# Loads of summed rows earlier in SyncE's order, and no cells for the all-padding block

### What does this kernel compute?

```python
x = x + L0(h)   # two spline convolutions: xw = einsum('ni,kio->nko', h, W); gather xw[src, widx]; segment_sum by dst; / degree
x = x + L1(h)   # out = segment_sum(norm[:, None] * x[src], dst)
x = x + L2(h)   # edge MLP: relu(cat(x[src], x[dst], ef) @ W1 + b1) @ W2, segment_sum, node MLP
x = x + L3(h)   # three times segment_sum(cat(x[dst], x[src], ea) @ W.T + b, dst) and relu, batchnorm between
```

### Which lines change?

Three things. In the sum passes SyncE's load of `AG` for a node step is taken out of the step's first slot and put one to three places earlier, ahead of the count loads of its place; in pass 2 VectorE gets one more wait, on its own earlier step, before it uses these rows. In the last two steps of the other passes the last load of `AG` is put ahead of the table stores of the step before, and in passes 5 and 6 the first three thirds are issued ahead of the wait for the table. The last block, which is all padding, gets no cells: no matmuls, no copies, no store.

```diff
         self.lag = self.units - self.steps + TAIL
         self.zero_from = ROWS_STEP * (self.steps - TAIL)
+        assert nodes <= self.rows - P
 
         self.last_tile = -(-edges // P)
...
 
 
-        t_cell = [dram(f"t_cell{l}", (z.rows * PAIRS, PAIR_W)) for l in range(2)]
+        t_cell = [dram(f"t_cell{l}", ((z.rows - P) * PAIRS, PAIR_W)) for l in range(2)]
         t_gcn = dram("t_gcn", (z.rows, SPLIT_W), BF16)
         t_p = dram("t_p", (z.rows, HID))
...
             def store_cells(ph, k, b):
 
+                if is_step(k * NB + b, z.blocks - 1):
+                    return
                 sp.wait_ge(sem(f"{ph}_xw_act"), 3 * (k * NB + b + 1) + 3)
                 hold(sp)
...
                 n = len(XW[ph])
                 for b in range(n):
-                    sp.wait_ge(sem(f"{ph}_cells_stored{b}"), 16 + 16 * z.steps * len(range(b, NB, n)))
+                    sp.wait_ge(sem(f"{ph}_cells_stored{b}"), 16 + 16 * (z.steps * len(range(b, NB, n)) - (b == (NB - 1) % n)))
                     hold(sp)
 
...
                     store_rows(ph, t["out"], k, X[:, bass.ds(k * NB, NB), :], "out", sem("n7_x_ready"), o + 1)
 
-            def end_phase(n):
+            def end_phase(n, first_loads=None):
 
                 if n == 0:
...
                         sp.dma_start(t_mp[n - 4].rearrange("(b p) c -> p b c", p=P)[:, blocks_in(q), :],
                                      HS[:, blocks_in(q), :]).then_inc(sem("mp_stored"), 16)
+                    if first_loads:
+                        first_loads()
                     sp.wait_ge(sem("mp_stored"), 16 * PARTS * (n - 4))
                     hold(sp)
...
                         for s in range(SLOTS):
                             node(s, k)
-                tail_steps(lambda s, k: node_slot(n, s, k, k, CREDIT_STORE + 16 * (gb + z.groups)))
+                for k in range(z.steps - TAIL, z.steps):
+                    for s in range(SLOTS):
+                        if k < z.steps - 1 and s == SLOTS - SLOTS // 2:
+                            load_sums(n, k + 1, CREDIT_STORE + 16 * (gb + z.groups))
+                        node_slot(n, s, k, k, CREDIT_STORE + 16 * (gb + z.groups) if k == z.steps - TAIL else None)
 
             def load_keys():
...
 
                 def node(s, o, k, half):
-                    landed = None if half is not None else CREDIT_STORE + 16 * (gb + (k + z.gather_lag) * UNIT - 1)
-                    node_slot(n, s, o, k, landed)
-
-                def last_node(s, o, k, half):
-                    node_slot(n, s, o, k, None if half is not None else CREDIT_STORE + 16 * (gb + z.gather_groups))
+                    node_slot(n, s, o, k, None)
+
+                def early_sums(w, i):
+
+                    late = not isinstance(w, int) or w >= 2
+                    k = {0: 2 * w - 4, SLOTS - 2: 2 * w - 3}.get(i) if late else None
+                    if is_step(w, GATHER_PAIRS - 1) and i == PAIR * SLOTS - 4:
+                        k = GATHER_STEPS - TAIL
+                    if k is not None:
+                        load_sums(n, k, CREDIT_STORE + 16 * (gb + (k + z.gather_lag) * UNIT - 1))
+
+                def first_thirds():
+                    for b in range(THIRDS):
+                        load_third(b, b)
 
                 if n == 2:
                     load_keys()
-                end_phase(n)
+                end_phase(n, first_thirds if n in (5, 6) else None)
                 if n in (2, 4):
                     sp.dma_start(HS, table.rearrange("(b p) c -> p b c", p=P)).then_inc(split_in, 16)
                 if n == 2:
                     for h in range(2):
                         sp.wait_ge(counts_out[h], 16 * TILES * (z.build_groups // 2 + 1 - h))
                         hold(sp)
-                for b in range(THIRDS):
-                    load_third(b, b)
+                if n in (2, 4):
+                    first_thirds()
 
                 def pair(w):
                     for i in range(PAIR * SLOTS):
+                        early_sums(w, i)
                         sum_steps(n, node, w, i)
                         next_thirds(w, i)
 
                 sum_pairs(sp, pair)
-                sum_tail(last_node)
+                load_sums(n, GATHER_STEPS - 1, CREDIT_STORE + 16 * (gb + z.gather_groups))
+                sum_tail(node)
                 sp.wait_ge(sem("sums_in"), since(f"n{n + 1}", "sums_in") + 16 * GATHER_STEPS)
                 hold(sp)
...
 
 
-            with sp.Fori(0, z.steps) as k:
+            with sp.Fori(0, z.steps - 1) as k:
                 for b in range(NB):
                     store_cells("n0", k, b)
+            for b in range(NB):
+                store_cells("n0", z.steps - 1, b)
             for n in range(len(passes)):
                 per_route(sp, flag, lambda: (sum_pass if n in sum_passes else fast_pass)(n), lambda: slow_pass(n))
...
             def cells(ph, k, b):
 
+                if is_step(k * NB + b, z.blocks - 1):
+                    return
                 for v in range(5):
                     if v % 2:
...
 
             def cells(ph, k, b):
+                if is_step(k * NB + b, z.blocks - 1):
+                    return
                 free_cells(act, ph, k, b)
                 for v in range(0, 5, 2):
...
 
             def cells(ph, k, b):
+                if is_step(k * NB + b, z.blocks - 1):
+                    return
                 free_cells(dve, ph, k, b)
                 for q in range(1, 5, 2):
...
                 if s == 1:
                     if half is None:
+                        dve.wait_ge(sem("stage0"), since("n3", "stage0") + o)
                         sums_arrived("n3", k)
                         link(v.tensor_reduce(XC[:, :, :], thirds(sums(SPLIT_W)), AX.X, ALU.add))
                         tell("sums_used")
```

### What did one profiled run look like?

The page is one execution under the profiler, slowest core; times in us unless marked ns, Lnnn a source line. Parts: engine busy times, 40 slices in busy tenths (PEclk is TensorE's granted clock), DMA queues, the critical chain, the costliest instruction groups (busy, mean ns, idle before and its releaser), DMA issues. The chain is left out here.

```text
span 11883.9 us, 165512 instructions
## 1 busy us (share of the span) xinstructions
PE 7348.3 (62%) x48623; PEld 6320.8 (53%) x48623; DVE 5166.3 (43%) x11399; ACT 1313.1 (11%) x2925; POOL 8164.1 (69%) x8588
## 2 busy tenths in 40 slices
PE   4566666655666665212147766666665887787787
PEld 2444444444444444111137765565555787787777
DVE  6445555543555555776732233444444223223222
ACT  3301111110000000111100001111111000000000
POOL 0377777757777776777777647777776775775675
PEclk9878888877777787555568887777777998898889
DMA  7746666666666665000048764444443987887888
GB/s 289 265 136 196 205 196 194 202 208 208 221 221 229 233 220 185 1 1 1 1 140 287 277 207 117 121 121 122 121 121 103 311 296 245 295 298 255 289 292 279
DMA packets 965933, 2290.75 MB, mean 193 GB/s; under 512 B 349373, under 2 KB 569374, under 8 KB 843118
## 3 DMA queue, kind: packets, MB, share of 16 engines
q1 hardware_dynamic: 474926, 1435.04, 32.8%
q0 software_dynamic: 327840, 670.27, 20.2%
q10 hardware_dynamic: 162720, 179.43, 5.0%
HBM read 1711.68 MB, written 572.30 MB: 192 GB/s over the span
## 5 line engine op out<-in xcount | busy, mean ns | idle before, releaser
L869 POOL DMA_INDIRECT BIG<-t_cell,IDX x3330 | 3151.6, 946 | 1541.3 <-issue 1534.3
L1056 PE MATMUL PS<-BIG,OH 128*128 128x273 f32 (+3 forms) x12510 | 3094.5, 405 | 1056.0 <-DVE BIG L1885 969.7
L1056 PEld LDWEIGHTS PS<-BIG,OH 128*128 128x128 f32 (+1 forms) x12510 | 2405.3, 222 | 1616.6 <-issue 1184.5
L869 POOL DMA_INDIRECT BIG<-t_mp,IDX x1890 | 1791.3, 948 | 858.9 <-issue 847.9
L1139 PE MATMUL PS<-BIG 128*128 128x192 bf16 x24948 | 2336.7, 254 | 67.2 <-DMA BIG<-counts 64.6
L1139 PEld LDWEIGHTS PS<-BIG 128*128 128x128 bf16 x24948 | 2233.7, 102 | 110.5 <-issue 91.3
L869 POOL DMA_INDIRECT BIG<-t_p,IDX x1665 | 1592.9, 957 | 603.7 <-issue 602.5
L1885 DVE TENSOR_TENSOR BIG<-BIG,PS 128x1280 f32<-128x1280 f32 x666 | 989.2, 1485 | 1482.8 <-DMA BIG<-t_cell,IDX 1482.4
L846 POOL DMA_INDIRECT counts<-BIG x1065 | 1031.1, 968 | 391.9 <-issue 323.6
L1862 DVE TENSOR_TENSOR OH<-REL,PS 128x640 f32<-128x640 f32 (+1 forms) x1503 | 1212.0, 813 | 137.7 <-PE PS L1056 47.0
L1090 PE MATMUL PS<-BIG 128*128 128x128 f32 x3330 | 642.7, 361 | 789.3 <-DVE BIG L1892 780.1
(11 more groups left out here) (217 smaller groups left out, 5041.7 us busy)
## 6 DMA issues: line engine op xcount, KB each, us to landing
BIG<-counts SPq DMA_DIRECT2D x756, 1056.0 KB
t_cell<-BIG SPq DMA_DIRECT2D x198, 1280.0 KB, 5.4
counts<-BIG SPq DMA_DIRECT2D x37, 5400.0 KB
BIG<-in_dst_row ACTq DMA_DIRECT2D x333, 240.0 KB
BIG<-t_cell,IDX POOLq DMA_INDIRECT x3330
BIG<-t_mp,IDX POOLq DMA_INDIRECT x1890
BIG<-in_ef ACTq DMA_DIRECT2D x333, 80.0 KB
BIG<-t_p,IDX POOLq DMA_INDIRECT x1665
```

What stands on the lines that cost most here:

```text
L869: nc.gpsimd.indirect_dma_start(to[:, j, :], None, table, bass.IndirectOffsetOnAxis(ap=IDX[:, at, column:column + 1], axis=0)).then_inc(gat ...
L1056: last = nc.tensor.matmul(WIN[:, 0:out_w], hot[:, j * P:(j + 1) * P], src[:, j, :], start=False, stop=(c == CHUNKS - 1 and j == CT - 1))
```

### How fast was the old version?

| | |
|---|---|
| time, median of 3 runs | 11894.57 us (11887.56 to 11897.29) |
| the profiled execution, span | 11883.9 us |
| PE busy | 7348.3 us (62%) |
| POOL busy | 8164.1 us (69%) |
| DVE busy | 5166.3 us (43%) |
| DMA, mean over the span | 193 GB/s |
| `AG<-acc` to landing in passes 4 to 6 (36 loads, median) | 7.9 us |
| `t_cell<-BIG` to landing (198 stores of 1,280 KB, median) | 5.4 us |

### What was predicted before the run?

It took GpSimd's back-to-back gathers to pace passes 4 to 6, TensorE's stalls counting only as lag. Gains of 90, 70 and 29 us sum to 189, giving 11,706; it predicted 11,710 us, range 11,640 to 11,800.

### Did it help?

Run time went down by 2.3%.

The changed kernel took 11632.17 us (median, 11627.66 to 11643.32) beside 11895.93 us of the kernel before on the same chip: 263.8 us less, a ratio of 0.9773 with a 95% interval of 0.975 to 0.9796. The profiled execution's span went from 11883.9 to 11625.9 us.

The account below looks back on a forecast made before the run.

Parts of the forecast that it names:

- the mechanism: Sum passes: issuing nearly all `AG` loads two or three places earlier removes nearly all of 376 us of TensorE stalls.
- What paces the passes: Passes 4 to 6: GpSimd's 630 back-to-back gathers take 786 us and pace the pass; TensorE's stalls count only as lag.
- The lag that stays: Pass 4's end: of 51 us lag some 20 must stay; 30 us gained on each of passes 4 to 6.
- about 7 us a step: Passes 4 to 6: TensorE's stall at a node step's transposes, against 11 us in pass 2.
- Pass 2: Some 60 us of GpSimd's waiting for TensorE's buffers goes, and part of the lag too: 70 us.
- The rest: Three pass ends 5 us each, padding block about 5.4 in each of two tables, last step 3: together 29 us.
- The two doubts: 48 early loads might hold SyncE, some 4 us each, up to 190 us lost; DMA might limit the gain.
- The sum of 189 us: Whole kernel: total gain, from 90 in passes 4 to 6, 70 in pass 2 and 29 for the rest.

### Why the mechanism held and the size fell short

**Main cause.** In the four passes that only sum gathered rows (2, 4, 5 and 6), TensorE stalled at nearly each node step until VectorE had summed accumulator rows (`AG`) whose load SyncE had issued too late: 376.4 us in all, 26.3 us after the change. What this cost was mostly lag, the time from GpSimd's last gather of a pass to TensorE's sum of the last chunk (five gathers): 65.7, 51.2, 51.3 and 52.7 us in the four passes, 13.2, 6.8, 6.3 and 8.2 after the change. In pass 2 the stalls also held back the gathers, by 56.8 us. With only these loads moved, the kernel before went from 11882.2 to 11631.6 us, 250.6 us; with all the rest of the change and these loads put back it went to 11846.8 us, 35.4 us. The whole change measured 263.8 us.

**What paces the passes: right.** The prediction said that GpSimd's gathers, 630 of 0.948 us and a gap of 0.30, set the length of passes 4 to 6, so that TensorE's stalls count only as its lag behind the last gather. After the change the gathers of passes 4 to 6 take 788 to 791 us from first to last, before 787 to 790. With 16 of the 33 matmuls of each dense piece left out of the kernel before, they took 787 to 790. The Trainium skill, "DMA: Bandwidth & Descriptors", section "SWDGE vs HWDGE vs iDMA", says that for a transfer issued from GpSimd a core of that engine computes the descriptors in software. The trace agrees as far as it goes: POOL is busy 0.946 to 0.957 us on average on a gather, whichever of the tables it reads.

**The lag that stays: wrong, and this is the step that failed.** The prediction took the 51 us between pass 4's last gather and its last chunk, held that some 20 of them must stay for landing, the last chunk and its thirds (pieces of the dense sum), and so put 30 us on each of passes 4 to 6. What stays is 6.3 to 8.2 us: without stalls TensorE does each chunk as its gathers land, and waits for them. Passes 4, 5 and 6 gave 44.1, 40.7 and 46.8 us, 131.6 in place of 90. The 20 us had no row behind them. The stalls were also read as about 7 us a step in these passes; 232.1 us over 41 stalls is 5.7, but their sum was right and no term hung on it.

**Pass 2: wrong in the same way.** The prediction gave it 70 us, about 60 for GpSimd's wait for buffers that TensorE had not freed and the little left for the lag. The first part was right, 56.8 us between the first and the last gather. The second was a full lag like that of the other passes, 65.7 us, with stalls of 11.9 and 9.6 us behind the last gather; it fell to 13.2, and the break to the next pass from 97.5 to 36.9 us, 60.6. Together 117.4.

**The rest: not settled, and more likely put too high.** Three pass ends with a hidden load, a padding block less in two tables and the last step were put at 29 us. Up to pass 2's first gather the two profiled kernels differ by 4.5 us; over the profiles of all six kernels measured, the three that keep the old order and the padding block there reach it at 6118.3, 6123.6 and 6124.3 us, the three without at 6113.8, 6105.6 and 6103.6, 14.4 us less on average. Pass 3 gave 4.5. With the moved loads put back, all these parts and the early first loads of dense pieces measured 35.4 us, of which some 12 in pass 4 are not explained; added to the 250.6 of the moved loads alone, that is more than the 263.8 of the whole, so the gains overlap.

**The two doubts: neither came true.** The prediction saw a slower end if each of the 48 early loads held SyncE until its sums had landed, some 4 us each. SyncE was held in this way, but rarely: once in pass 2, 7.5 us, and in passes 4 to 6 six times, 44.5 us in all, where the kernel before has 2 such waits of 3.9 us. SyncE's wait after, from 9080 us on:

```profile
SPq L500 <- DMA acc<-STG: 44.5, 6, 12.2
```

TensorE's waits for count loads fell all the same, from 64.6 to 43.6 us in all. Nor did DMA, the other doubt, slow the gathers: in pass 2's gather stretch it went from 0.82 of its time at 286 GB/s to 0.91 at 320 GB/s, and the 630 gathers took 789.7 us, GpSimd's own pace.

The sum of 189 us was thus too small by the lag in four passes: 41.6 in passes 4 to 6 and 47.4 in pass 2, less some 20 of the rest that the two profiles don't show.

### What carries over to other kernels?

Where an engine that runs at a fixed pace feeds another, ask whether stalls of the second are hidden inside the stretch and show only as its lag at the stretch's end. Read the time between the last transfer issued and the last piece worked off. Here nearly all of it could go: 6.3 to 13.2 us of 51.2 to 65.7 stayed, one or two pieces of work. A load belongs in its queue about its landing time ahead of its use, measured in the work of the engine that would stall, and not of the engine that waits: a lead of one place (6 to 7 us of TensorE's work) against 7.9 us to landing was enough in passes 4 to 6, with VectorE still waiting 252.7 us in all, and left stalls of 3.3 us a step in pass 2. Once the stalls are gone, look at what paces next; here it is the count of gathers.

### What did the runs show of the hardware?

TensorE's granted clock followed its idle time in these three stretches. Pass 4's gather stretch before, after, and with half of the dense work left out (window, its length, busy time and count of PE, PEld, DVE, ACT and POOL, then granted clock, DMA share, GB/s):

```profile
9213.00:10004.00 791.00, 650.83 (x6937) 627.83 (x6937) 193.63 (x428) 30.33 (x103) 598.80 (x630) 0.92 0.88 304
```

```profile
9086.00:9877.00 791.00, 672.62 (x7313) 654.86 (x7314) 209.96 (x460) 32.53 (x108) 598.53 (x630) 0.95 0.90 317
```

```profile
9139.00:9929.00 790.00, 487.93 (x4322) 447.27 (x4322) 206.25 (x455) 31.98 (x107) 598.29 (x630) 0.82 0.88 316
```

Of the two levels, 1.2 and 2.4 GHz, the engine had the upper one for more of the stretch once its stalls were gone, and for less of it when half the work was missing. A piece of the kernel before shows the cost of one stall:

```profile
9604.61 0.87 PE L948 MATMUL PS<-IDENT,ST 128*128 128x128 f32 x3 [6.43 <-DVEq L1655]
9605.62 0.98 PE L1056 MATMUL PS<-BIG,OH 128*128 128x192 bf16 x5
9606.40 7.23 PE L1139 MATMUL PS<-BIG 128*128 128x192 bf16 x66
...
9618.84 5.77 PE L1139 MATMUL PS<-BIG 128*128 128x192 bf16 x66
```

Behind a stall of 6.43 us the chunk and 66 dense matmuls took longer than the same work later on, 7.23 against 5.77 us for the 66, with a granted clock of 0.78 over the first and 1.00 over the second, so on these 66 alone the stall cost some 1.5 us beyond its own length. Behind three other stalls of this pass (7.1 to 7.3 us) the 66 took 6.48, 7.21 and 7.79 us. The Trainium skill, "TensorE: Matmul & The Clock Gate", "Part 1: The HAM clock gate", says that the throttled state is the default and that activity releases it; the trace agrees, 0.95, 0.92 and 0.82 by falling activity. Also not expected: leaving out 16 of the 33 matmuls of each dense piece raised the mean of one from 254 to 279 ns.
